# Layer 1 attention in another order: first scores and shifted scores in parts, a bank for the last weighted values, centring in the mixture of experts

## The diff under test

- The first scores and the first shifted scores are two functions of their own, which wait for each high or low part where it is first read.
- VectorE takes the first maxima ahead of the second row's key parts and normalisation. The second row's queries are turned behind the first shift. Scores of step 2 are no longer interleaved with the shifted scores of step 1, nor those of step 3 with step 2.
- The selector is made first on GpSimd; keys' diagonals wait for the high part or the low part, not for both; both low diagonals of the second row's queries come behind all of its keys' diagonals.
- The last weighted values go to the upper half of psE, and the turning of the first row's output (TO) moves behind them. ScalarE copies ring pieces 1 to 4 at other places of its list.
- Fillers: 3 in place of 6 ahead of the first scores, none in place of 2 at the second maxima, and 2 fewer at the end.
- The centring of the query weights of layers 2 and 3 moves from the attention's end into units 4 and 6 of the mixture of experts, on GpSimd.

```diff
--- before.py
+++ after.py
@@ -1122,6 +1122,8 @@
         psT = ps("psT", [P, 512])
         psB = ps("psOT", [P, 512])
         psOT = psB[:, 0:REG * P].rearrange("p (r n) -> p r n", r=REG)
+        otbank = lambda m: (psE[:, HG:, :].rearrange("p h n -> p (h n)")[:, 0:REG * P].rearrange("p (r n) -> p r n", r=REG)
+                            if L1 and m == M - 1 else psOT)
         psA = ps("psA", [P, 512])
         vout = lambda j: psT if L1 and j == NI - 1 else psA if L1 else psO
         nowhere = psE[:, 0:HG, :].rearrange("p h n -> p (h n)")
@@ -1139,7 +1141,7 @@
         s_on, s_ot, s_oc, s_y, s_x = S("out_divided"), S("out_transposed"), S("oT_copied"), S("projected"), S("x_updated")
         if L1:
             s_sq, s_var, s_rstd = S("q_squares"), S("q_variances"), S("q_rstd")
-            s_eps, s_rows = S("eps_set"), S("w_centred")
+            s_eps = S("eps_set")
             s_kf, s_qf = S("k_weighted"), S("q_weighted")
             s_qbh, s_qbl = S("q_high_diagonal"), S("q_low_diagonal")
         else:
@@ -1270,11 +1272,6 @@
             n = w["L1n"]
             nc.vector.tensor_scalar(qf[j][:], halves(qfbank(j)), n[:, 0:1], n[:, 1:2], ALU.mult, ALU.add).then_inc(s_qf, 1)
 
-        def pool_rows(pool):
-
-            for i, m in enumerate(("L2", "L3")):
-                nc.gpsimd.tensor_tensor(w[m + "q"][:], w[m + "q"][:], bc(c.w_means[:, 1 + i, :], 1, KC), ALU.subtract).then_inc(s_rows, 1)
-
         def act_KR(act, j):
 
             wait(act, s_k, j - B + 1)
@@ -1349,6 +1346,13 @@
             for dst, src in ((diag_h, high), (diag_l, low)):
                 nc.gpsimd.tensor_tensor(dst[j % 2][:, k], bc(src[j % 2][:].bitcast(F32)[:, k, :], 1, HG), bc(mask[:], 2, P),
                                         ALU.mult).then_inc(s_done, 1)
+
+        def pool_key_diagonal(pool, j, k, part):
+
+            wait(pool, (s_kh, s_kl)[part], j + 1)
+            dst, src = ((kbh, kh), (kbl, kl))[part]
+            nc.gpsimd.tensor_tensor(dst[j][:, k], bc(src[j][:].bitcast(F32)[:, k, :], 1, HG), bc(mask[:], 2, P),
+                                    ALU.mult).then_inc(s_kb, 1)
 
         def pool_KB(pool, j, k):
 
@@ -1493,6 +1497,32 @@
             if me is not None and shift_too:
                 pe_shift(pe, me)
 
+        def pe_first_scores(pe):
+
+            wait(pe, s_qh, 1)
+            wait(pe, s_qf, 1)
+            wait(pe, s_kb, 1)
+            for i, (a, z) in enumerate(((qh[0], kbh[0]), (qh[0], kbl[0]), (ql[0], kbh[0]))):
+                if i == 1:
+                    wait(pe, s_kb, 2)
+                if i == 2:
+                    wait(pe, s_ql, 1)
+                for g in range(2):
+                    rows = slice(g * RT, (g + 1) * RT)
+                    last = nc.tensor.matmul(psS[:, g * HG:(g + 1) * HG, :], a[rows, 0, :], z[rows, 0], start=i == 0, stop=i == 2)
+            last.then_inc(s_s, 1)
+
+        def pe_first_shifted(pe):
+
+            wait(pe, s_kl, 1)
+            wait(pe, s_qbh, 1)
+            for i, (a, z) in enumerate(((kh[0], qbh[0]), (kl[0], qbh[0]), (kh[0], qbl[0]))):
+                if i == 2:
+                    wait(pe, s_qbl, 1)
+                for g in range(2):
+                    rows = slice(g * RT, (g + 1) * RT)
+                    nc.tensor.matmul(psE[:, g * HG:(g + 1) * HG, :], a[rows, 0, :], z[rows, 0], start=i == 0, stop=i == 2)
+
         def pe_shift(pe, me):
 
                 j, s, k, r = where(me)
@@ -1521,7 +1551,7 @@
 
             wait(pe, s_mb, m)
             wait(pe, s_kh if L1 else s_kl, made_tk[0])
-            c.pe_keep_clock(psT[:], (1, 2, 0, 0)[m] if L1 else {0: 5, 1: 3, 8: 5}.get(m, 2))
+            c.pe_keep_clock(psT[:], (1, 0, 0, 0)[m] if L1 else {0: 5, 1: 3, 8: 5}.get(m, 2))
             wait(pe, s_mx, (m + 1) * ND)
             nc.tensor.transpose(psT[:, 0:P], mxp[:], c.ident[:]).then_inc(s_mt, 1)
             made_tm[0] = m + 1
@@ -1544,14 +1574,17 @@
             wait(pe, s_ex, m + 1)
             if s == 0:
                 wait(pe, s_vc, j - B + 1)
-            wait(pe, s_os, m)
+            if L1 and m == M - 1:
+                wait(pe, s_ex, M)
+            else:
+                wait(pe, s_os, m)
             vals = sh.values(j % 2)
             for q in range(REG):
                 for o in range(SLOTS):
                     for t in range(TILES):
                         i = (q * TILES + t) * SLOTS + o
                         h = s * 2 * HG + i
-                        last = nc.tensor.matmul(psOT[t * TW:(t + 1) * TW, q, :], vals[:, h // SLOTS, o, :], pT[m % 2][:, i, :],
+                        last = nc.tensor.matmul(otbank(m)[t * TW:(t + 1) * TW, q, :], vals[:, h // SLOTS, o, :], pT[m % 2][:, i, :],
                                                 start=o == 0, stop=o == SLOTS - 1, skip_group_check=True)
             last.then_inc(s_pv, 1)
 
@@ -1559,7 +1592,7 @@
 
             wait(act, s_pv, m + 1)
             wait(act, s_o, m - 1)
-            nc.scalar.copy(oS[m % 2][:], psOT).then_inc(s_os, 1)
+            nc.scalar.copy(oS[m % 2][:], otbank(m)).then_inc(s_os, 1)
 
         turned = [0]
 
@@ -1745,30 +1778,33 @@
                     pe_TK(pe, 1)
                     c.pe_keep_clock(psE[:, HG:, :].rearrange("p h n -> p (h n)"), 8)
                     pe_TQ(pe, 0)
-                    c.pe_keep_clock(nowhere, 6)
-                    pe_scores(pe, ms=0)
-                    pe_scores(pe, me=0, shift_too=False)
-                    pe_TQ(pe, 1)
+                    c.pe_keep_clock(nowhere, 3)
+                    pe_first_scores(pe)
+                    pe_first_shifted(pe)
                     pe_TM(pe, 0)
                     pe_scores(pe, ms=1)
                     pe.wait_ge(s_sel, 1)
                     pe_shift(pe, 0)
+                    pe_TQ(pe, 1)
                     pe_TM(pe, 1)
-                    pe_scores(pe, ms=2, me=1)
+                    pe_scores(pe, me=1)
+                    pe.wait_ge(s_qf, B)
                     pe_O(pe, 0)
+                    pe_scores(pe, ms=2)
+                    pe_scores(pe, me=2, shift_too=False)
+                    pe_turn_back(pe, 1)
                     pe_TM(pe, 2)
-                    pe_scores(pe, ms=3, me=2)
-                    pe_turn_back(pe, 1)
+                    pe_scores(pe, ms=3)
+                    pe_shift(pe, 2)
                     pe_O(pe, 1)
                     pe_TM(pe, 3)
                     pe_scores(pe, me=3)
                     pe_turn_back(pe, 2)
                     pe_O(pe, 2)
+                    pe_O(pe, 3)
                     pe_TO(pe, 0)
-                    pe_O(pe, 3)
                     pe_turn_back(pe, 4)
                     pe_Y(pe, 0)
-                    c.pe_keep_clock(nowhere, 2)
                     pe_TO(pe, 1)
                     c.pe_keep_clock(nowhere, 2)
                     pe_Y(pe, 1)
@@ -1880,17 +1916,17 @@
                     dve_weigh_queries(dve, 0)
                     dve_QL(dve, 0)
                     dve_variance(dve, 1)
+                    dve_M(dve, 0)
+                    dve_norm(dve, 1)
+                    dve_MB(dve, 0)
+                    dve_M(dve, 1)
                     dve_KL(dve, 1)
-                    dve_norm(dve, 1)
-                    dve_M(dve, 0)
+                    dve_MB(dve, 1)
                     dve_weigh_queries(dve, 1)
-                    dve_MB(dve, 0)
                     dve_QL(dve, 1)
-                    dve_M(dve, 1)
-                    dve_MB(dve, 1)
                     dve_M(dve, 2)
+                    dve_MB(dve, 2)
                     ring_low(dve, v, 0)
-                    dve_MB(dve, 2)
                     dve_M(dve, 3)
                     dve_MB(dve, 3)
                     dve_R(dve, 0, 0)
@@ -1979,21 +2015,23 @@
                 pool.wait_ge(c.s_late, c.n_late)
                 wait(pool, c.s_later, 0 if L1 else c.n_later)
                 if L1:
+                    nc.gpsimd.tensor_tensor(sel[:], bc(c.seg_rows[:], 1, HG), bc(shift[:], 2, P), ALU.mult).then_inc(s_sel, 1)
                     for j in range(B):
                         pool_ln(pool, j)
-                    nc.gpsimd.tensor_tensor(sel[:], bc(c.seg_rows[:], 1, HG), bc(shift[:], 2, P), ALU.mult).then_inc(s_sel, 1)
                     for k in range(KC):
-                        pool_KB(pool, 0, k)
+                        for part in range(2):
+                            pool_key_diagonal(pool, 0, k, part)
                     for k in range(KC):
                         pool_low_diagonal(pool, 0, k)
                     for k in range(KC):
-                        pool_KB(pool, 1, k)
+                        for part in range(2):
+                            pool_key_diagonal(pool, 1, k, part)
+                    for k in range(KC):
                         pool_low_diagonal(pool, 1, k)
                     for j in range(B):
                         pool_bias(pool, j)
                     for j in (1, 2):
                         ring_low(pool, nc.gpsimd, j)
```

(19 more changed lines are left out.)

## What the kernel has to compute

```python
q = _ln((x @ Wq + bq).reshape(b, s1, H, HD), qn_w, qn_b)
k = _ln(kv[..., :HD], kn_w, kn_b)              # 112 keys
k_dca = _ln(kv_dca[:, :, 0], kn_dca_w, kn_dca_b)  # 16 keys
def _attn(q, k, v):
    s = jnp.einsum('bhqd,bhkd->bhqk', q, k) * SCALE
    p = jax.nn.softmax(s, axis=-1)
    return jnp.einsum('bhqk,bhkd->bqhd', p, v)
ctx = _attn(qT, kT, vT) + _attn(qT, k_dcaT, v_dcaT)
x = x + ctx @ Wo + bo
```

## The kernel as it stood

| what | value |
|---|---|
| time, median of 3 runs | 332.39 us (331.77 to 333.6) |
| time of the profiled execution | 332.47 us |
| its span on the slowest core | 330.7 us |
| busy PE / VectorE / ScalarE / GpSimd, whole span | 302.3 / 235.2 / 179.8 / 177.9 us |
| layer 1 attention, about 115.6 to 147 us | 31.4 us |
| 122 to 129 us, of 7.00: PE / VectorE / ScalarE / GpSimd | 5.28 / 6.79 / 5.31 / 6.64 us |
| 129 to 135 us, of 6.00 | 5.43 / 3.98 / 5.25 / 6.00 us |
| 135 to 141 us, of 6.00 | 5.05 / 4.03 / 4.64 / 5.65 us |
| 141 to 147 us, of 6.00 | 5.84 / 4.77 / 1.33 / 0.55 us |
| 165 to 200 us (mixture of experts), of 35.00 | 34.34 / 27.78 / 22.55 / 23.09 us |
| granted clock, TensorE, in all these stretches | 1.00 |

### Profiler output for the unedited kernel

The page is one execution under the profiler, slowest core; times in us unless marked ns, Lnnn a source line. Parts: engine busy times, 40 slices in busy tenths (PEclk is TensorE's granted clock), DMA queues, the critical chain, the costliest instruction groups (busy, mean ns, idle before and its releaser), DMA issues. The chain is left out here.

```text
span 330.7 us, 7065 instructions; the slowest of 8 cores (328.1 to 330.7 us)
## 1 busy us (share of the span) xinstructions
PE 302.3 (91%) x2431; PEld 243.3 (74%) x2431; DVE 235.2 (71%) x536; ACT 179.8 (54%) x436; POOL 177.9 (54%) x186
## 2 busy tenths in 40 slices
PE   6897799999999997989999999889989899899993
PEld 2576699988689755757899998456664566499993
DVE  3666667774488797776579773566778767489995
ACT  1567677776256577825676654145432356275640
POOL 1299805082174589912243795879635750106881
PEclk9999799999999999999999999999999999999999
DMA  6959510727000076009534100660000000252000
GB/s 170 275 195 274 111 51 0 287 42 254 0 3 0 1 198 247 3 1 250 213 145 143 51 0 3 200 232 2 2 1 2 2 0 2 69 220 97 0 2 32
DMA packets 12380, 31.25 MB, mean 95 GB/s; under 512 B 4149, under 2 KB 7993, under 8 KB 10426
## 3 DMA queue, kind: packets, MB, share of 16 engines
q1 hardware_dynamic: 12058, 29.37, 27.8%
q0 software_dynamic: 288, 1.44, 1.5%
HBM read 30.54 MB, written 0.26 MB: 93 GB/s over the span
## 5 line engine op out<-in xcount | busy, mean ns | idle before, releaser
L121 ACT CAST moe_wh<-moe_raw 128x768 fp32r<-128x768 f32 x45 | 37.2, 833 | 0.0
L129 DVE TENSOR_TENSOR moe_wl<-moe_raw,moe_wh 128x768 fp32r<-128x768 f32 x35 | 34.6, 990 | 3.6 <-ACT moe_wh L121 3.6
L1539 ACT ACTIVATE L_pT<-L_psE 128x1024 f32<-128x1024 f32 x20 | 20.5, 1024 | 25.5 <-PE L_psE L1503 25.5
L3163 POOL TENSOR_TENSOR L1moe_hl<-L1moe_hf,L1moe_hh 128x256 fp32r<-128x256 f32 x22 | 20.0, 921 | 25.1 <-ACT L1moe_hh L3203 22.4
L1518 DVE TENSOR_REDUCE L_mxp<-L_psS 128x8 f32<-128x1024 f32 (+2 forms) x24 | 24.7, 1042 | 7.7 <-PE L_psS L1489 7.4
L544 POOL TENSOR_TENSOR moe_wl<-moe_raw,moe_wh 128x1024 fp32r<-128x1024 f32 x9 | 21.4, 2376 | 9.3 <-ACT moe_wh L534 8.7
L129 POOL TENSOR_TENSOR moe_wl<-moe_raw,moe_wh 128x768 fp32r<-128x768 f32 x12 | 22.7, 1889 | 2.5 <-DVE L3moe_hl L2448 2.2
L534 POOL CAST moe_wh<-moe_raw 128x1024 fp32r<-128x1024 f32 x9 | 11.2, 1253 | 22.1 <-PE l_psY L701 22.1
L711 DVE TENSOR_REDUCE l_ss<-l_sq 128x4 f32<-128x512 f32 x16 | 10.4, 680 | 13.1 <-ACT l_sq L753 13.1
L3002 PE MATMUL L1moe_psGU<-L1in_xh,moe_wh 128*128 128x256 f32 x88 | 18.2, 288 | 0.8 <-issue 0.7
L3002 PE MATMUL L1moe_psGU<-L1in_xh,moe_wl 128*128 128x256 f32 x88 | 17.6, 281 | 0.0
(11 more groups left out here) (502 smaller groups left out, 1050.0 us busy)
## 6 DMA issues: line engine op xcount, KB each, us to landing
moe_raw<-in_L_pack SPq DMA_DIRECT2D x14, 1152.0 KB, 8.4
moe_raw<-in_L_attn SPq DMA_DIRECT2D x12, 512.0 KB, 6.4
moe_raw<-in_L_pack SPq DMA_DIRECT2D x2, 768.0 KB, 5.2
L1moe_spread<-in_c_gate_spread POOLq DMA_DIRECT2D x1, 1152.0 KB, 11.4
moe_raw<-in_L_pack SPq DMA_DIRECT2D x1, 384.0 KB, 3.1
x<-in_x SPq DMA_DIRECT2D x1, 256.0 KB, 3.1
w_L1q<-in_L_xattn_Wq SPq DMA_DIRECT2D x1, 256.0 KB
w_L1d<-in_L_xattn_Wkv_dca SPq DMA_DIRECT2D x1, 256.0 KB
```

Source lines behind the costliest of these rows:

```text
L121: copy(self.c.wh[:, s], self.c.raw[:, s]).then_inc(self.s_hi, 1)
L129: ops.tensor_tensor(self.c.wl[:, s], self.c.raw[:, s], self.c.wh[:, s].bitcast(F32), ALU.subtract).then_inc(self.s_lo, 1)
L1539: nc.scalar.activation(pT[m % 2][:], psE[:], ACT.Exp, scale=SCALE).then_inc(s_ex, 1)
L3163: nc.gpsimd.tensor_tensor(hl[u % SETS][:], hf[u % HF][:], hh[u % SETS][:].bitcast(F32), ALU.subtract).then_inc(s_hl, 1)
```

## On the chip

Run time stayed within half a per cent, up by 0.49%.

| | before | after |
|---|---|---|
| time, median of 10 runs each | 332.14 us | 334.26 us |
| time of the profiled execution, its span on the slowest core | 332.47, 330.7 us | 334.13, 332.3 us |
| first work of the attention to the first gate and up product, all cores | 35.4 to 35.5 us | 34.5 to 34.6 us |
| first to last gate and up product, all cores | 48.9 to 49.1 us | 51.2 to 51.3 us |
| from there to the last turning of layer 2's first input, all cores | 7.9 us | 7.9 us |

The ratio is 1.0049 (95% interval 1.0031 to 1.0067), so about 1.6 us more (1.0 to 2.2). One disturbed execution of each kernel, over 350 us long, is in the medians and left out of the ratio. The four stretches are worked out for each core from the start times of three groups of TensorE; 0.8 us less and 2.3 us more make about 1.5 us.

What follows compares the result with a forecast made beforehand. The prediction took layer 1's attention to be bound by a chain of waits between engines, with its gain reaching the end. The last copy's 1.4 us off 332.39 gave about 331.0 us, between 329.8 and 332.4.

Steps and rivals of the forecast that it cites:

- The chain of waits bounds the attention, and what it gains reaches the end: Layer 1's attention: waits from engine to engine that no engine fills; the TensorE-bound mixture of experts starts when they end.
- The first scores 0.6 us sooner, the first maxima at about 123.3, the first exponentials about 2 us sooner: Attention's start: only the last of three products needs the low queries; first maxima at about 123.3 us instead of 125.06.
- The last exponentials 0.9 us sooner, the last copy of weighted values 1.4 us sooner: Attention's middle and end: last exponentials about 0.9 us before 138.80; last copy about 141.1 instead of 142.44.
- Those 1.4 us are the attention's gain: Attention's end: the last copy's 1.4 us was taken as the sum, 332.39 - 1.4, about 331.0 us.
- The centring lay ahead of 5.56 us of idle time of GpSimd, so taking it away gains nothing, and GpSimd has room for it in the mixture of experts: Centring's old place and the mixture of experts: removing it gains nothing, as GpSimd then stood idle 5.56 us; GpSimd has room.
- The strongest way to end slower: Attention's end and mixture's start: late low diagonals, ring copies and lost clock give about 333.6 us; slower by over 0.5%: 0.13.

## Review

### Why the prediction was wrong

The kernel was forecast at 331.0 us, 1.4 us faster, and took 334.26 us, 1.0049 of the time before. The main cause: the centring of layer 2's and 3's query weights, put on GpSimd into units 4 and 6 of the mixture of experts, meets there two small VectorE instructions of the rotation table. Each waits for the centring to end and takes 1.23 and 1.27 us in place of 0.17 and 0.16. Behind them stand the splits of weights that TensorE's next products wait for. Two units of TensorE (a unit is one of the 22 steps of the mixture, 2.24 to 2.26 us where nothing waits) last 1.07 and 1.09 us longer, and the stretch from the first to the last gate and up product 51.2 in place of 49.0 us. With both centrings left out it took 49.0 us and the kernel 0.9961 of the time before; with one left out 50.1 us and 1.0001.

- **The chain of waits bounds the attention, and what it gains reaches the end.** Right. Its start of the mixture of experts came 0.8 us sooner on all cores, and all that follows that mixture took the same 122.9 to 123.0 us.
- **The first scores 0.6 us sooner, the first maxima at about 123.3, the first exponentials about 2 us sooner.** Right: the maxima started at 123.45 and the exponentials at 126.45 in place of 128.33.
- **The last exponentials 0.9 us sooner, the last copy of weighted values 1.4 us sooner.** 0.6 and 1.4 us were measured.
- **Those 1.4 us are the attention's gain.** This term was mis-sized: 0.8 us. The values that VectorE divides were turned back 1.1 us sooner (141.86 against 142.98), but VectorE was busy with two splits of weights until 142.28; the sum ended one step too soon, at a copy, and did not ask what the engine behind it was doing. VectorE was late there for a reason of the same kind as the main cause: the new order set an earlier division beside a split of weights on GpSimd, and it took 1.72 us in place of 0.32. What that meeting alone costs was not tried; by an estimate from these rows it is at most the 0.4 us from 141.86 to 142.28. And of the 0.8 us the new order brings only 0.3: the old order with the centring alone moved gained about 0.5.
- **The centring lay ahead of 5.56 us of idle time of GpSimd, so taking it away gains nothing, and GpSimd has room for it in the mixture of experts.** This is the step that failed, in both halves: it put at nothing what cost 2.3 us. With the centring alone moved, the attention was 0.5 us shorter: at its old place a VectorE instruction with both inputs in SBUF had taken 1.12 us in place of 0.29, beside the second centring (139.47 to 140.73). And GpSimd had the room, about 1.3 us idle in each unit there, but VectorE had not. The step priced an instruction by the idle time of its own engine, and never looked at what ran beside it on the other one.
- **The strongest way to end slower: late low diagonals and ring copies eat the gain, and the clock falls for want of fillers, for 333.6 us.** This wasn't it. The granted clock was 1.00 through the end of the attention and the start of the mixture of experts. The clock did fall, on seven of eight cores, in the run with the centring put back at the end of the new attention: VectorE's two splits took 3.02 us, TensorE stood up to 2.55 us, then ran at 0.50 for 3.4 to 6.8 us, and the attention took up to 38.4 us. The one core whose clock stayed took 36.0. With this order and its fewer fillers it was the centring that let the clock fall; the move, though it cost 2.3 us, also kept it up. Whether the two fillers left out there would have kept it up too was not tried.

The Trainium skill has the rule for this. "SBUF — State Buffer", in "SBUF: two separate sides", says that VectorE and GpSimd share one pair of ports under an exclusive lock: of a GpSimd instruction and a VectorE one that works in a two-port mode or has two SBUF inputs, the one that starts first keeps the pair to its end. This trace agrees: `rt_ang` started 0.10 us behind the centring and ended 0.03 us after it; that it worked in such a mode, having one input in SBUF, no view shows. The same page of the Trainium skill, in "Who interferes with whom", says that a VectorE instruction with at most one SBUF input outside those modes isn't touched. The trace agrees: in the run with the centring in units 15 and 17 the products that read a PSUM bank kept their 0.42 us beside it.

With the centring in units 15 and 17 that meeting was avoided and the stretch was back at 48.9 to 49.1 us, but the last low part of the hidden values stood behind the second centring, which cost 1.2 us after the stretch, and the kernel came out at 1.0003 (0.9968 to 1.0038). With the centring left in units 4 and 6 and the small instructions one unit later, these were back at 0.17 us, but two splits of weights met the centring and took 1.38 and 1.53 us in place of 0.95, and the stretch took 50.6 to 50.7 us. What stays open: whether a place between those, or in GpSimd's 11.2 us of idle time ahead of its first low part, gives the 0.9961 of the kernel without centring. It wasn't tried.

### What to carry to other kernels

Before moving an instruction into an engine's idle time, lay the other engine's timeline beside it: for some of their work in SBUF GpSimd and VectorE are one resource (here divisions, splits of weights and small products with a constant, but not products that read PSUM), so a 1.3 us instruction off the critical path can stop a 0.17 us one on it. Put it beside instructions of VectorE that read PSUM or, though no run here tried that, beside time in which both engines stand idle, and not at the very end of a list that still has work for TensorE behind it. And compare the duration of the same instruction in the two traces: such a wait is in no list of waits, for it is booked as busy time of the one that waits.

### What the runs showed of the hardware

- The price of such a meeting was what was left of the other instruction, whatever the size of the one that waited: 128x4 and 128x8 numbers took 1.23 and 1.27 us beside a centring of 1.30 us, and a division of 128x128 that takes 0.29 us took 1.72 beside a split of 1.82 us on GpSimd that had begun 0.26 us ahead of it.
- It goes both ways. GpSimd's subtraction of the hidden values took 0.73 to 0.75 us alone, 0.94 to 0.96 where a split of weights on VectorE (0.95 us) had begun 0.6 us ahead, and up to 1.46 where one had begun 0.1 to 0.2 us ahead, in the kernel before.
- Two splits in a row on VectorE, 1.94 us by themselves, took 3.02 beside the centring; a single one took 1.38 and 1.53 in place of 0.95, of which 0.56 and 0.71 lay before the centring's end (174.61 to 175.17 and 180.73 to 181.44) and 0.82 behind it in both.
- After TensorE had stood 2.55 us with 0.35 us of work in the 2 us before 144, its granted clock went to 0.77 and then 0.50, and it was still at 0.50 to 150 though the engine was busy for 2.00 of 2.00 us from 148 on. On the core that had stood 2.49 us it stayed at 1.00.
